# Selected-row lists and the experts in one program: earlier gathers, no list copies, three row buffers, early weights, second bias on VectorE

## The diff under test

The loop over a register becomes straight code in the program that makes the lists, so each list is read where it was written. GpSimd gathers expert e as soon as list e exists; `begun` is made by VectorE. TensorE begins with the experts after the last list, as they share PSUM banks. There are three row buffers in place of two. b1 and b2 of all experts, and the weights of the first two, are loaded at the start of the lists' program; b2 is spread over the partitions and added by VectorE, which then multiplies, each on half an expert at once. A scatter begins when its first half is there.

```diff
-            BANKS = (0, 6, 2)
+            BANKS = (0, 2, 5)
...
+                pool.wait_ge(p_saved, 48)
+                def gather(e):
+                    if e >= NX:
+                        pool.wait_ge(y_ready, (e - NX) * 2 + 2)
+                    pool.wait_ge(idx_ready, e + 1)
+                    for i in range(SL):
+                        pool.indirect_dma_start(out=x[:, e % NX, i, :], out_offset=None, in_=table_rows,
+                                                in_offset=bass.IndirectOffsetOnAxis(ap=index_all[:, e, i:i + 1], axis=0)).then_inc(gathered[e % NX], 16)
+                def scatter(e):
+                    if e >= 1:
+                        pool.wait_ge(added, e * (SL * 16))
+                    for c in range(2):
+                        pool.wait_ge(y_ready, e * 2 + c + 1)
+                        for i in range(CH4 * c, CH4 * (c + 1)):
+                            pool.indirect_dma_start(out=out_rows, out_offset=bass.IndirectOffsetOnAxis(ap=index_all[:, e, i:i + 1], axis=0),
+                                                    in_=y[:, e % 2, i, :], in_offset=None, compute_op=ALU.add).then_inc(added, 16)
+                gather(0)
+                gather(1)
                 for e in range(E8):
-                    if e == 0:
-                        pool.wait_ge(first_ready, 1)
-                    if e >= 2:
-                        pool.wait_ge(begun_used, e - 1)
-                    pool.tensor_scalar(begun[:, e % 2, :], slot_row[:, :], first[:, e:e + 1], None, ALU.is_ge).then_inc(begun_ready, 1)
+                    if e + 2 < E8:
+                        gather(e + 2)
+                    scatter(e)
+                pool.wait_ge(added, E8 * SL * 16)
...
             def _(sp):
+                sp.dma_start(b2[:, :, :], A["b2"].partition_broadcast(128)).then_inc(b_in, 16)
+                for e in range(E8):
+                    for f in range(FC):
+                        sp.dma_start(b1[:, e, f:f + 1], A["b1"][e, f * 128:(f + 1) * 128].rearrange("(p a) -> p a", a=1)).then_inc(b_in, 16)
+                load_expert(0)
+                load_expert(1)
                 sp.wait_ge(pm_ready, 1)
...
+                def turn(e, c):
+                    n = e * 2 + c
+                    if e == 0:
+                        pe.wait_ge(idx_ready, E8 - 1 + c)
...
+                def down(e, c):
+                    n = e * 2 + c
+                    pe.wait_ge(hid_ready, n * FC + FC)
+                    if n >= 2:
+                        pe.wait_ge(summed, n - 1)
+                    for s in range(4):
+                        for f in range(FC):
+                            last = pe.matmul(ps[:, 5 + c, s * D:(s + 1) * D], hid[:, c, f, s * 128:(s + 1) * 128], w2[:, e % 2, f, :],
+                                             start=(f == 0), stop=(f == FC - 1))
+                    last.then_inc(down_ps, 1)
...
+                def begin(e):
+                    dve.tensor_scalar(begun[:, e % 2, :], slot_row[:, :], first[:, e:e + 1], None, ALU.is_ge).then_inc(begun_ready, 1)
+                dve.wait_ge(first_ready, 1)
+                begin(0)
+                begin(1)
                 for e in range(E8):
...
+                    if e + 2 < E8:
+                        begin(e + 2)
                     dve.wait_ge(passed_ready, e + 1)
...
-        ffn(nc, A, out_rows, table_rows, index_all, ident, ones, passed)
...
+                        dve.tensor_tensor(tiles, ps[:, 5 + c, :].rearrange("p (s d) -> p s d", d=D), b2[:, e:e + 1, :].to_broadcast([128, CH4, D]),
+                                          ALU.add).then_inc(summed, 1)
+                        dve.wait_ge(summed, n + 1)
+                        dve.tensor_tensor(tiles, tiles, x[:, e % NX, CH4 * c:CH4 * (c + 1), D + e:D + e + 1].to_broadcast([128, CH4, D]),
+                                          ALU.mult).then_inc(y_ready, 1)
```

More of the change, by code:

```diff
@@ L1579, in build @@
         NG = 3
+        NX = 3
         M0 = P1 // 32 * 32
@@ L1637, in build @@
             place = sb("place", [128, SL])
+            w1 = sb("w1", [128, 2, F])
+            w2 = sb("w2", [128, 2, FC, D])
+            b1 = sb("b1", [128, E8, FC])
+            b2 = sb("b2", [128, E8, D])
+            x = sb("x_rows", [128, NX, SL, GW])
+            xT = sb("xT", [128, 2, 512])
+            hid = sb("hid_e", [128, 2, FC, 512])
+            y = sb("y_rows", [128, 2, SL, D])
             ps = pb("moe_ps", [128, 8, 512])
@@ L1647, in build @@
                 "scanned", "room_ps", "room_ready", "taken_ready", "upto_ready", "first_ps", "first_ready", "rise_ps", "rise_ready", "rise_last"))
-            begun_ready, begun_used, reach_ps, passed_ready, place_ready, idx_ready = (sem(n) for n in (
-                "begun_ready", "begun_used", "reach_ps", "passed_ready", "place_ready", "idx_ready"))
+            begun_ready, reach_ps, passed_ready, place_ready, idx_ready = (sem(n) for n in (
+                "begun_ready", "reach_ps", "passed_ready", "place_ready", "idx_ready"))
             bidiag_ready = sem("bidiag_ready")
+            w_in = [sem("w_in0"), sem("w_in1")]
+            gathered = [sem("gathered0"), sem("gathered1"), sem("gathered2")]
+            b_in, xT_ps, xT_ready, up_ps, hid_ready, down_ps, summed, y_ready, added = (sem(n) for n in (
+                "b_in", "e_xT_ps", "e_xT_ready", "e_up_ps", "e_hid_ready", "e_down_ps", "e_summed", "e_y_ready", "added"))
             made, halves_ready, consts_ready = sem("made"), sem("halves_ready"), sem("consts_ready")
@@ L1703, in _, with load_expert @@
+                gather(0)
+                gather(1)
+                for e in range(E8):
+                    if e + 2 < E8:
+                        gather(e + 2)
+                    scatter(e)
+                pool.wait_ge(added, E8 * SL * 16)
             @block.sync
             def _(sp):
+                def load_expert(e):
+                    sp.dma_start(w1[:, e % 2, :], A["W1"][e]).then_inc(w_in[e % 2], 16)
+                    sp.dma_start(w2[:, e % 2, :, :], A["W2"][e].rearrange("(c p) d -> p c d", p=128)).then_inc(w_in[e % 2], 16)
@@ L1711, in _ @@
                 sp.wait_ge(p_saved, 48)
+                for e in range(2, E8):
+                    sp.wait_ge(down_ps, e * 2 - 2)
+                    load_expert(e)
             @block.scalar
@@ L1727, in _ @@
                                ACT.Copy).then_inc(rise_ready, 1)
+                act.wait_ge(b_in, 16 * (1 + E8 * FC))
+                for e in range(E8):
+                    for c in range(2):
+                        n = e * 2 + c
+                        act.wait_ge(xT_ps, n + 1)
+                        if n >= 2:
+                            act.wait_ge(up_ps, n * FC - FC)
+                        act.activation(xT[:, c, :], ps[:, 7 * c, :], ACT.Copy).then_inc(xT_ready, 1)
+                    for c in range(2):
+                        n = e * 2 + c
+                        if n >= 2:
+                            act.wait_ge(down_ps, n - 1)
+                        for f in range(FC):
+                            act.wait_ge(up_ps, n * FC + (f + 1))
+                            act.activation(hid[:, c, f, :], ps[:, 1 + f, :], ACT.Gelu, bias=b1[:, e, f:f + 1]).then_inc(hid_ready, 1)
             @block.tensor
@@ L1791, in _, with up @@
                     last.then_inc(reach_ps, 1)
-                    if e < E8 - 2:
-                        pe.wait_ge(reach_ps, e + 1)
-                        pe.sem_inc(begun_used, 1)
+                def turn(e, c):
+                    n = e * 2 + c
+                    if e == 0:
+                        pe.wait_ge(idx_ready, E8 - 1 + c)
+                    if c == 0:
+                        pe.wait_ge(gathered[e % NX], (e // NX + 1) * (SL * 16))
+                    if n >= 2:
+                        pe.wait_ge(xT_ready, n - 1)
+                    for s in range(4):
+                        last = pe.transpose(ps[:, 7 * c, s * 128:(s + 1) * 128], x[:, e % NX, 4 * c + s, 0:D], ident[:, :])
+                    last.then_inc(xT_ps, 1)
+                def up(e, c):
+                    n = e * 2 + c
+                    if c == 0:
+                        pe.wait_ge(w_in[e % 2], (e // 2 + 1) * 32)
+                    pe.wait_ge(xT_ready, n + 1)
+                    for f in range(FC):
+                        if n >= 1:
+                            pe.wait_ge(hid_ready, n * FC + (f + 1 - FC))
+                        pe.matmul(ps[:, 1 + f, :], w1[:, e % 2, f * 128:(f + 1) * 128], xT[:, c, :], start=True, stop=True).then_inc(up_ps, 1)
+                def down(e, c):
+                    n = e * 2 + c
+                    pe.wait_ge(hid_ready, n * FC + FC)
+                    if n >= 2:
+                        pe.wait_ge(summed, n - 1)
+                    for s in range(4):
+                        for f in range(FC):
+                            last = pe.matmul(ps[:, 5 + c, s * D:(s + 1) * D], hid[:, c, f, s * 128:(s + 1) * 128], w2[:, e % 2, f, :],
```

(78 more changed lines are left out.)

## What the kernel has to compute

```python
def _L0_ffn_ref(x, Wr, W1, b1, W2, b2):      # x: 12,608 rows of D=128
    E, F, CAP = (8, 512, 1024)
    x_flat = x.reshape(N, Dd)
    logits = x_flat @ Wr
    probs = jax.nn.softmax(logits, axis=0)
    vals, idx = jax.lax.top_k(probs.T, C)
    selected = x_flat[idx]
    h = gelu(einsum('ecd,edf->ecf', selected, W1) + b1[:, None, :])
    out_e = einsum('ecf,efd->ecd', h, W2) + b2[:, None, :]
    weighted = vals[..., None] * out_e
    output = zeros_like(x_flat).at[idx.reshape(-1)].add(weighted.reshape(-1, Dd))
...
h = h + _L0_attn_ref(_layernorm(h, axis=-1))
h = h + _L0_ffn_ref(_layernorm(h, axis=-1), ...)
```

## The kernel as it stood

| what | before |
|---|---|
| median of 3 runs (lowest, highest) | 3221.7 us (3208.65 to 3222.16) |
| profiled execution, its own time | 3220.84 us |
| its span | 3219.1 us |
| second program, from its first instruction to the end of the span | 2982.1 to 3219.1 us |
| one gather issue on GpSimd (median busy, and gap to the next) | 0.94 us and 0.30 us |
| one scatter issue on GpSimd (median busy, and gap to the next) | 1.54 us and 0.30 us |
| last scatter issued | 3211.47 us |

### One profiled run, no edit

How to read it: one execution, slowest core, us unless ns; L and a number is a source line. 1 busy time by engine, 2 the same in 40 slices (tenths; PEclk the granted TensorE clock), 3 DMA queues, 4 the chain that set the end, 5 groups by cost and what they waited for, 6 DMA issues and landing times. The chain is left out here.

```text
span 3219.1 us, 87529 instructions
## 1 busy us (share of the span) xinstructions
PE 2881.1 (90%) x27838; PEld 2112.7 (66%) x27838; DVE 2224.1 (69%) x6057; ACT 1995.7 (62%) x3650; POOL 1552.6 (48%) x1794
## 2 busy tenths in 40 slices
PE   8779999999999999999999999999999968872785
PEld 8746666677666666866666668666666857761553
DVE  7647777778677776867777768777776868967100
ACT  6437777666677776657777656677775768840221
POOL 0245555325455552545555326455551357772577
PEclk9859999989899998989999979999997989985897
DMA  8433333302233332023333302233331001221233
GB/s 336 159 72 84 89 83 86 79 9 41 70 84 84 89 84 51 10 59 88 84 84 87 83 9 39 74 89 84 84 90 35 2 6 50 55 56 3 61 67 33
DMA packets 210643, 227.90 MB, mean 71 GB/s; under 512 B 53920, under 2 KB 196094, under 8 KB 210430
## 3 DMA queue, kind: packets, MB, share of 16 engines
q1 hardware_dynamic: 198840, 216.40, 27.4%
q0 software_dynamic: 11264, 8.66, 1.9%
q10 hardware_dynamic: 326, 0.15, 0.0%
HBM read 50.18 MB, written 17.51 MB: 21 GB/s over the span
## 5 line engine op out<-in xcount | busy, mean ns | idle before, releaser
L1035 DVE TENSOR_REDUCE negmax<-ps 99x4 f32<-99x792 f32 x1024 | 1004.9, 981 | 265.1 <-PE ps L738 256.2
L579 ACT ACTIVATE probs<-ps 99x792 f32<-99x792 f32 x1024 | 847.1, 827 | 343.7 <-PE ps L725 315.1
L725 PE MATMUL ps<-Q,K 49*99 49x198 f32 x4096 | 453.4, 301 | 63.9 <-ACT probs L579 59.6
L782 PE MATMUL ps<-probs,V 99*32 99x198 f32 (+1 forms) x8192 | 475.0, 351 | 0.0
L725 PEld LDWEIGHTS ps<-Q,K 49*99 49x99 f32 x4096 | 266.5, 167 | 231.2 <-ACT probs L579 104.7
L738 PE MATMUL ps<-K,Q 48*99 48x198 f32 x4096 | 378.9, 264 | 11.0 <-DVE negmax L1035 7.9
L478 POOL CAST hi<-xqk 128x396 fp32r<-128x396 f32 x256 | 132.7, 518 | 510.1 <-ACT xqk L558 500.6
L738 PEld LDWEIGHTS ps<-K,Q 48*99 48x99 f32 x4096 | 273.4, 168 | 25.7 <-DVE negmax L1035 14.8
L782 PEld LDWEIGHTS ps<-probs,V 99*32 99x32 f32 (+1 forms) x8192 | 221.5, 113 | 102.5 <-issue 5.8
L480 POOL TENSOR_TENSOR lo<-xqk,hi 128x396 fp32r<-128x396 f32 x256 | 268.4, 1048 | 20.5
L906 PEld LDWEIGHTS ps<-wfc,hid 128*99 128x99 f32 x2048 | 235.9, 166 | 33.1 <-issue 17.2
(11 more groups left out here) (246 smaller groups left out, 5593.9 us busy)
## 6 DMA issues: line engine op xcount, KB each, us to landing
Q<-hi SPq DMA_DIRECT2D x512, 99.0 KB, 3.4
K<-hi SPq DMA_DIRECT2D x512, 99.0 KB, 3.5
xt<-in_x SPq DMA_DIRECT2D x16, 2352.0 KB, 9.5
Q<-lo SPq DMA_DIRECT2D x256, 99.0 KB, 3.5
K<-lo SPq DMA_DIRECT2D x256, 99.0 KB, 3.5
out_dram<-h SPq DMA_DIRECT2D x64, 98.0 KB
table<-r_g SPq DMA_DIRECT2D x64, 98.0 KB
Q<-mT SPq DMA_DIRECT2D x256, 6.2 KB
```

What stands on the lines that cost most here:

```text
L579: act.activation(probs[:, 2 * g:2 * g + 2, :], ps[0:R, 0:2, 0:2 * W], ACT.Exp, scale=SCALE).then_inc(probs_ready, 1)
L725: last = pe.matmul(ps[0:R, o, t * W:(t + 1) * W], K[rows, b, c, im * W + t * R:im * W + (t + 1) * R], Q[rows, b, c, im * W:(im + 1) * W], ...
L782: last = pe.matmul(ps[32 * i:32 * i + 32, 4, c * W:(c + 1) * W], V[0:rows_k, b, im * 2 + tk, hd, :], probs[0:rows_k, im * HEADS + hd, tk * ...
L1035: dve.tensor_reduce(negmax[:, im, :, :, c].rearrange("p t o -> p o t"), ps[0:R, 2:4, 0:2 * W].rearrange("p o (t c) -> p o t c", t=2), AX.X ...
```

## Expected

GpSimd's issuing of indirect DMAs was taken to pace the last 237 us, after a chain of lists, gather and matmuls at the start. 30 + 10 = 40 us off 3221.7 gave about 3181 us, range 3167 to 3197.

## On the chip

The edit saved 1.1% of the run time.

| what | before | after |
|---|---|---|
| median of 4 runs (lowest, highest) | 3215.18 us (3196.59 to 3222.16) | 3174.12 us (3166.2 to 3184.45) |
| ratio, 95% interval | | 0.9894 (0.9854 to 0.9935) |
| profiled execution, its own time | 3220.84 us | 3176.77 us |
| its span | 3219.1 us | 3175.1 us |
| last stage: from VectorE's copy `first` to the end of the span | 263.3 us (3219.1 - 2955.82) | 219.8 us (3175.1 - 2955.28) |

What follows compares the result with a forecast made beforehand.

Steps and rivals of the forecast that it cites:

- The start: From lists to first scatter: gathers issue from list 0 on, first scatter ends near 3015 instead of 3045.4; 30 us.
- The steady part: Behind the first scatter: twelve list copies gone at about 0.8 us each give 10 us; GpSimd still sets the pace.
- The price of a copy: On GpSimd, a list copy costs 0.19 us plus 0.85 to 0.89 idle against a 0.30 gap: about 0.8 us.
- TensorE's side in the steady part: TensorE needs about 20 us per expert against GpSimd's new 25, so early weights and the bias bring nothing more there.
- The way to the other side: Each of GpSimd's 128 issues 0.5 us longer: 64 us eat the gain, ending near 3245 us; chance of slower 0.02.

## Afterwards

### Why the prediction was right, and where its terms were off

**What caused the gain.** GpSimd's issuing of indirect DMAs bounds the last stage. The change made it start with the first list (6.8 us into the stage in place of 27.6), took its longest idle time out (14.74 us in the kernel before) and shortened its gaps. With the third row buffer taken away again the stage lost 13.0 us of the 43.5, an idle time of 13.93 us ahead of the third gather. With the gathers held back until the last list it lost 16.5. With list copies and GpSimd's own semaphore increments put back it lost 11.6. With the bias matmuls and late weights put back on TensorE's side it lost only 4.2. With all four undone together, 40.8 of 43.5 us were gone and the kernel took 0.9973 of the time before.

**The sum.** Forecast were 40 us and 3181 us; measured were 41 us by the medians and 3174.12 us, and 43.5 us in the last stage of the profiles. Two terms make up the forecast, and both were off, in opposite directions: that the sum came within 4 us is in part luck. The interval of the ratio (0.9854 to 0.9935) is about 21 to 47 us of the time before, so the medians alone could not tell 40 from 30.

**The start, forecast 30 us, measured 36.5** (the first scatter ended 89.4 us into the stage before and 52.9 after). The forecast had the three sets of gathers end near 2993, and they ended at 2993.02. It had TensorE begin near 2984, after eight lists of about 3.0 us each, and the first scatter near 3000, so that GpSimd would wait some 7 us for the first results. TensorE began at 2976.74: a list took 2.6 us and the last two, which have no `begun` beside them, 2.1; and in the code the first half of the rows waits for the seventh list only, not for the last. So the results were there at 2993.16 as the gathers ended at 2993.02, and the forecast wait was 0.41 us instead. The mechanism was as forecast, the length of the lists and the start of TensorE were mis-sized.

**The steady part, forecast 10 us, measured 6.9** (43.5 - 36.5, by unrounded numbers). The forecast took 1.6 us off each expert's 26.57; measured were 25.1 to 25.6, so 0.9 to 1.5 off. The copies with their increments were worth 0.73 us each (11.6 / 16), 8.7 us for the twelve behind the first scatter, and what the forecast had not seen is that VectorE's new multiply holds up a gather that starts while it runs: six gathers behind the first scatter took 0.10 to 0.47 us longer, 1.7 us in all. With the bias matmuls and late weights put back, VectorE takes its results from PSUM straight to the scaled rows and no such multiply exists; there an expert took 25.04 to 25.11 us.

**The price of a copy, forecast 0.8 us.** The total per copy was nearly right (0.73 us), its cause was not: the forecast put it down to the copy. Copies alone, put back in straight code, cost 2.6 us in all; with the increments 11.6. The gap of 0.81 to 0.89 us behind a copy was mostly that of a semaphore increment that GpSimd made between the copy and the issue, and the loop over a register had no part in it: with the increments the gap was as long in straight code.

**TensorE's side in the steady part, forecast to bring nothing.** That held: with 64 bias matmuls and late weights put back, only the first scatter waited for results, 5.94 us, and no later one did. The forecast's 20 us of TensorE per expert are those with the bias matmuls (20.3 us from one expert's results to the next where TensorE does not wait for rows); without them it was 15.4 us.

**The way to the other side** was that straight code or VectorE beside it would lengthen each issue by 0.5 us. Straight code did not, the gaps stayed at 0.30 us; VectorE did lengthen some issues, by 0.1 to 0.5 us, but only about ten of the 128.

### What to carry to other kernels

Where one engine issues everything, read its timeline as a stream: what the first item waits for, each idle time behind it, and the gaps between items; a part of a change is worth what it takes out of that stream, as long as no other chain ends later (here TensorE's first results came within 0.14 us of the end of the gathers, and TensorE delayed by itself cost 4.2 us). A further buffer pays when it lets the stream run on until the first result is there; here three sets of gathers fill just that time. Between two instructions look at the gap as well as at the instruction: the copies of 0.19 us cost 0.17 us each beyond a plain gap, the signal behind each 0.5 to 0.6.

### What the runs showed of the hardware that was not expected

**A gather issue that starts while certain VectorE operations run is held until they end.** A plain gather issue takes 0.94 us. The timelines of VectorE and of GpSimd in the changed kernel, around one multiply of the steady part:

```profile
3063.28 0.69 DVE L2030 TENSOR_TENSOR y_rows<-moe_ps,b 128x512 f32<-128x512 f32 x1 [1.43 <-PE moe_ps L1883]
3064.01 0.69 DVE L2033 TENSOR_TENSOR y_rows<-y_rows,x_rows 128x512 f32<-128x512 f32 x1
```

```profile
3062.98 0.94 POOL L1717 DMA_INDIRECT x_rows<-table,index_all  x1 [0.30 <-issue]
3064.23 1.29 POOL L1717 DMA_INDIRECT x_rows<-table,index_all  x1 [0.30 <-issue]
3065.82 0.94 POOL L1717 DMA_INDIRECT x_rows<-table,index_all  x1 [0.30 <-issue]
```

The gather that starts 0.47 us before the multiply ends takes 0.35 us longer. Which of the two starts first counts, and which operation it is. The timeline of all engines in the same kernel, around the results of another expert:

```profile
3010.66 0.69 DVE L2030 TENSOR_TENSOR y_rows<-moe_ps,b 128x512 f32<-128x512 f32 x1 [2.09 <-PE moe_ps L1883]
...
3011.06 0.94 POOL L1717 DMA_INDIRECT x_rows<-table,index_all  x1 [0.30 <-issue]
...
3011.39 0.69 DVE L2033 TENSOR_TENSOR y_rows<-y_rows,x_rows 128x512 f32<-128x512 f32 x1
```

This gather starts while the add runs, which reads one operand from PSUM, and the multiply starts while the gather runs: neither lengthens it. `begun` beside the lists, which reads and writes SBUF, does lengthen a gather that starts while it runs:

```profile
2970.10 0.74 DVE L2001 TENSOR_SCALAR begun<-slot_row,first 128x1024 bf16<-128x1024 f32 x1
...
2970.57 1.09 POOL L1717 DMA_INDIRECT x_rows<-table,index_all  x1 [0.30 <-issue]
```

Here the overlap is 0.27 us and the issue 0.15 longer. In both cases, and in the other five gathers behind the first scatter that started under a multiply (overlaps of 0.22 to 0.58 us), the lengthening is the overlap less about 0.12 us, as if the issue stood still until VectorE was done. Operands in SBUF alone are not enough: a gather that started under 0.63 us of the lists' `tensor_reduce`, from SBUF to SBUF, took 0.94 us. A scatter issue can be held too: with the gathers kept back until the last list, the first scatter started 0.56 us before a multiply ended and its first issue took 2.08 us, against 1.64 in the changed kernel. The Trainium skill, on its page SBUF — State Buffer, section Who interferes with whom, says that VectorE and GpSimd share a port pair, that an operation in a two-port mode, which `tensor_scalar` can enter, locks it for its whole length, and that a `tensor_tensor` with two SBUF inputs contends with GpSimd's reads; it infers that descriptor generation escapes the latter. The rows above agree with the lock and with the contention (0.15 us for `begun`, a `tensor_scalar`, and 0.35 us for the multiply), though no row shows which mode `begun` ran in; on the last the measurement decides, as these issues, which also take row numbers from SBUF, were held by a `tensor_tensor`.

**The same comparison on two engines.** `begun` took 2.82 us on GpSimd in the kernel before (22.58 us for 8) and 0.71 to 0.74 us on VectorE; one of the eight in the changed kernel, which started while a gather was being issued, took 0.99 us.

**A semaphore increment that GpSimd makes itself between a copy and an issue lengthened the gap there by about 0.55 us** (for one scatter 0.85 in place of 0.28), while one ahead of a copy showed no cost in the rows. The two were put back together and not singly.
